# First attention of a four-part transformer kernel: reciprocals spread over the partitions by a transfer from memory instead of by TensorE products, and three banks for two in the projections' ring

## The chip, the cores and the metric

The kernel runs on one core of a Trainium2 chip. A core has five engines that run beside each other, each with its own instruction stream: TensorE (PE in the profile, its weight loads PEld) multiplies into PSUM, VectorE (DVE) and ScalarE (ACT) read PSUM and SBUF, GpSimd (POOL) works on SBUF alone, and SyncE (SP) issues transfers (DMA). ScalarE and GpSimd can issue transfers too. Engines wait for each other through semaphores. PSUM has eight banks of 128 partitions by 512 fp32 values.

The metric is the device time of one execution in microseconds (us). The kernel before was timed in 3 runs: median 1109.87 us, 1106.99 to 1110.35.

## The reference

The input is 16 sequences of 256 rows of 128 values. Four parts follow each other, each of the form x = x + f(layernorm(x)): an attention with 16 heads of 64, a feed-forward with eight experts of which each row uses two, a second attention with 16 heads of 8, and a dense feed-forward. The change touches only the first part:

```python
q = (hidden_states @ w_q).reshape(B, S, H, Dh)        # B=16, S=256, H=16, Dh=64
scores = einsum('bqhd,bkhd->bhqk', q, k) * Dh ** -0.5 + mask
attn = softmax(scores)
out = einsum('bhqk,bkhd->bqhd', attn, v).reshape(B, S, H * Dh) @ w_o
x = x + out
```

The mask lets a row attend to the 64 rows of its own segment and to the rows whose distance is a multiple of 4, so each group of rows ("block", 16 of them a sequence) needs 128 keys.

## The kernel before

Keys and values are never formed. The weights of queries and keys are multiplied once into `g_split`, those of values and output into `u_out`, and both are applied to the normalised input itself. fp32 accuracy comes from splitting a number into an fp16 high part and an fp16 rest, so one product is three matmuls (L861 to L863, L896, L913).

`attention0` works through the sequences in periods: `periods(body)` calls every engine's `body(b, n, i)` for b = -1 to 19, and every body has eight units u = 0 to 7. In body b TensorE does, unit by unit:

- `score(b, u)` (L896), six matmuls into one of two `scores` banks; ScalarE takes exp of it twice, to fp32 `prob` (L498) and to fp16 `prob_h` (L501); GpSimd subtracts them to `prob_l` (L425).
- `weigh(b, u-1)` (L913), six matmuls of these with the values' rows `comb` into the bank `wide`; ScalarE copies it to `num` (L509). One row of `num` is the softmax's denominator.
- the projections for the next sequence, which go through the bank pair `work`, called the ring: in units 0 to 2 eight query projections `project_q` (L861 to L863), each read by ScalarE (L489) and then by VectorE (L632); in units 3 to 6 eight products for the row maxima (L875), each reduced by VectorE (L637); then one transpose of the maxima (L884) and one of the input (L851). `ring_bank` (L842) lets a task start when the task before the last one in the same bank is read: with two banks it waits for task k-1 of the count `work_done`, which is the one before the previous.
- for the sequence before, b-1: `broadcast` (L917), two matmuls a unit of a 0/1 matrix `select` with the reciprocal rows `r_row` into the bank `aux`, which spread one reciprocal row over all partitions; VectorE's `normalise` (L658, instruction L666) multiplies that bank by `num` into `o`.
- `project_out` (L930), the product of `o` with `u_out` in fp32, 16 heads for each of two row tiles, cut over the units by the table `HEADS`; then VectorE adds it to x in `residual` (L671).

The denominators' way is: `move_den` (L303, SP) spreads one row of `num` over 64 partitions, `reciprocals` (L647, VectorE) inverts it (L650) and splits it into two fp16 parts (L654, L655), `move_rec` (L310, SP) puts them into rows, and `broadcast` spreads them. Each sequence does this in two halves of four units.

The order is written out by hand in the five `body` functions; nothing reorders it. SP's one queue also moves `comb` for the next sequence (16 transfers of 64 KB, L291 and L300), four `rows` transfers (L281) and the maxima's row (L321), in the order of its `body` (L324). In odd and even bodies VectorE also does parts of the router of the expert layer (L679 to L765), and in bodies 0 to 4 ScalarE issues a 1 MB transfer of zeros (L568).

## Time and profile before

| | value |
|---|---|
| median of 3 runs | 1109.87 us |
| the profiled execution's own time | 1109.05 us |
| its span (first to last instruction) | 1107.4 us |
| mean granted TensorE clock | 0.938 |
| PE busy | 934.8 us (84%) |
| PEld busy | 701.2 us (63%) |
| DVE busy | 823.1 us (74%) |
| ACT busy | 682.9 us (62%) |
| POOL busy | 495.2 us (45%) |

The page's slices show where in the program these are busy. Each digit is the busy share of 1/40 of the span, 27.7 us, in tenths; PEclk is the granted clock. The first attention is slices 2 to 18.

```profile
PE   4888999999999899995158998892499999999787
DVE  4676688888888878776147767773589888987396
ACT  3576667676666666751046666662167777777586
POOL 4353444655555564654511010013777677750142
PEclk9799999999999999997579999997569999999999
DMA  8242233222222122201232332111111111110012
```

A busy PE is not PE at its peak, since matmuls overlap: two that follow each other start closer together than one of them lasts. In the lists of single instructions the first number is the start, the second the length, and [..] the engine's idle time before it with what ended it.

### The profile page before, as it was taken

To read this page: it belongs to the slowest core of one execution; us is meant where nothing else is said; L and a number is where in the kernel's file an instruction comes from. 1 tells how busy PE (TensorE), PEld (TensorE's weight loads), DVE (VectorE), ACT (ScalarE), POOL (GpSimd) and SP (SyncE) were. 2 spreads that over 40 slices of the span, in tenths; PEclk is the share of its full clock that TensorE was granted. 3 is DMA by queue.
4 is the path that set the end of the run, shared out by engine and by line. 5 is a ranking of instruction groups with operands and counts; after the bars stand their busy time and mean duration, and the time that the engine had idled before them with its cause. 6 is when DMAs were issued, how large, how long until landed. Compare 5 with 4: busy or idle time off the path is not lost. (4 is left out here: it accounts for less than half of the span.)

```text
span 1107.4 us, 25286 instructions
## 1 busy us (share of the span) xinstructions
PE 934.8 (84%) x9152; PEld 701.2 (63%) x9152; DVE 823.1 (74%) x1905; ACT 682.9 (62%) x1320; POOL 495.2 (45%) x610
## 2 busy tenths in 40 slices
PE   4888999999999899995158998892499999999787
PEld 3577899888888888984035665562145555555455
DVE  4676688888888878776147767773589888987396
ACT  3576667676666666751046666662167777777586
POOL 4353444655555564654511010013777677750142
PEclk9799999999999999997579999997569999999999
DMA  8242233222222122201232332111111111110012
GB/s 188 53 106 53 72 80 80 55 53 55 55 48 58 41 60 48 63 12 45 60 91 81 118 104 76 53 30 38 52 50 54 48 50 48 46 42 18 1 22 56
DMA packets 104613, 65.39 MB, mean 59 GB/s; under 512 B 17715, under 2 KB 100116, under 8 KB 104496
## 3 DMA queue, kind: packets, MB, share of 16 engines
q1 hardware_dynamic: 88128, 45.46, 16.6%
q0 software_dynamic: 5760, 13.02, 4.1%
q10 hardware_dynamic: 10608, 5.37, 1.7%
q8 instruction: 70, 1.15, 0.4%
q14 instruction: 47, 0.39, 0.1%
HBM read 29.43 MB, written 18.87 MB: 44 GB/s over the span
## 5 line engine op out<-in xcount | busy, mean ns | idle before, releaser
L425 POOL TENSOR_TENSOR prob_l<-prob,prob_h 128x512 f16<-128x512 f32 x128 | 148.1, 1157 | 209.3 <-ACT prob_h L501 168.1
L1634 ACT ACTIVATE prob<-bank 128x512 f32<-128x512 f32 x256 | 148.4, 610 | 54.6 <-PE bank L1838 54.6
L1723 DVE TENSOR_REDUCE stat<-bank 128x2 f32<-128x512 f32 x256 | 164.1, 684 | 15.7 <-PE bank L1848 13.7
L498 ACT ACTIVATE prob<-bank,mask 128x512 f32<-128x512 f32 x128 | 88.1, 688 | 82.9 <-PE bank L896 79.5
L941 PE MATMUL bank<-u_out,o 128*128 128x128 f32 x1024 | 135.7, 276 | 0.0
L632 DVE TENSOR_TENSOR q<-bank,q 128x512 f16<-128x512 f32 x128 | 87.8, 688 | 60.7 <-ACT q L489 60.6
L941 PEld LDWEIGHTS bank<-u_out,o 128*128 128x128 f32 x1024 | 124.2, 192 | 1.3
L896 PE MATMUL bank<-q,xk 128*128 128x256 f16 x768 | 105.5, 274 | 5.6 <-DMA q<-m_neg 5.6
L1133 POOL DMA_DIRECT2D expert_out<-y x24 | 17.9, 745 | 180.2 <-ACT y L1200 180.2
L1266 DVE TENSOR_TENSOR hidden<-bank,gate 128x512 f32<-128x512 f32 (+1 forms) x96 | 56.3, 600 | 55.3 <-ACT gate L1183 55.1
L666 DVE TENSOR_TENSOR o<-bank,num 128x512 f32<-128x512 f32 x128 | 87.5, 683 | 8.7 <-PE bank L926 8.0
L489 ACT ACTIVATE q<-bank 128x512 f16<-128x512 f32 x128 | 76.5, 598 | 28.2 <-PE bank L863 27.3
L637 DVE TENSOR_REDUCE stat<-bank 128x4 f32<-128x512 f32 x128 | 85.4, 686 | 10.4 <-PE bank L875 9.2
L913 PE MATMUL bank<-prob_h,comb 128*128 128x256 f16 x512 | 90.8, 273 | 0.7 <-POOL prob_l L425 0.6
L501 ACT ACTIVATE prob_h<-bank,mask 128x512 f16<-128x512 f32 x128 | 87.3, 682 | 0.0
L509 ACT ACTIVATE num<-bank 128x512 f32<-128x512 f32 x128 | 77.0, 601 | 16.5 <-PE bank L913 14.2
L1838 PE MATMUL bank<-qk 32*128 32x256 f16 x512 | 79.2, 277 | 7.0 <-ACT prob L1634 6.9
L896 PEld LDWEIGHTS bank<-q,xk 128*128 128x128 f16 x768 | 74.1, 99 | 15.9 <-DMA q<-m_neg 8.0
L2229 POOL DMA_INDIRECT rows<-expert_out,take x64 | 67.8, 1059 | 30.6 <-issue 16.7
L861 PE MATMUL bank<-xk,g_split 128*128 128x256 f16 x256 | 70.9, 277 | 4.0 <-DVE q L632 2.4
L1848 PE MATMUL bank<-qk 32*128 32x256 f16 x512 | 65.1, 291 | 10.6 <-DMA qk<-low 4.4
L440 POOL DMA_INDIRECT slots<-y,put x64 | 65.7, 1026 | 18.1 <-issue 13.1
(231 smaller groups left out, 2522.9 us busy)
## 6 DMA issues: line engine op xcount, KB each, us to landing
comb<-xs SPq DMA_DIRECT2D x128, 64.0 KB, 2.1
comb<-rows SPq DMA_DIRECT2D x128, 64.0 KB, 2.3
slots<-zeros ACTq DMA_DIRECT2D x5, 1024.0 KB, 6.0
x_raw<-slots SPq DMA_DIRECT2D x7, 640.0 KB, 5.3
w_raw<-in_w SPq DMA_DIRECT2D x8, 512.0 KB, 3.5
expert_out<-y POOLq DMA_DIRECT2D x16, 256.0 KB, 3.3
rows<-xs SPq DMA_DIRECT2D x64, 32.0 KB
w_raw<-in_w SPq DMA_DIRECT2D x32, 64.0 KB, 3.4
```

Source lines behind the costliest of these rows:

```text
L425: g.tensor_tensor(prob_l[:, u % 2, :], prob[:, u % 2, :], prob_h[:, u % 2, :], ALU.subtract).then_inc(low_ready, 1)
L498: s.activation(prob[:, u % 2, :], scores[u % 2][:, :], ACT.Exp, bias=mask[:, u:u + 1], scale=SM0)
L501: s.activation(prob_h[:, u % 2, :], scores[u % 2][:, :], ACT.Exp, bias=mask[:, u:u + 1], scale=SM0).then_inc(high_ready, 1)
L632: d.tensor_tensor(q_of(par, 1, t), by_head(work[t % 2]), q_of(par, 0, t), ALU.subtract).then_inc(work_done, 1)
L637: d.tensor_reduce(stat[:, :, 2 * m:2 * m + 2].rearrange("p h a -> p a h"), work[m % 2][:, :].rearrange("p (a h k) -> p a h k", a=2, h=2), ...
L666: d.tensor_tensor(o[:, :, 64 * c:64 * c + 64].rearrange("p h (k s j) -> p k s h j", k=2, s=2)[:, :, k % 2, :, :], aux[:, :].rearrange("p ( ...
L896: last = t.matmul(bank[:, S * i:S * i + S], keys(par, kl, k), q[:, par, ql, k, :, :].rearrange("p h j -> p (h j)"), start=(i == 0 and n == ...
L913: last = t.matmul(wide[:, cols], comb[:, par, k, vl, :], parts[pl][:, cols], start=(i == 0 and n == 0), stop=(n == 2), skip_group_check=True)
L941: last = t.matmul(proj[:, P * tile:P * tile + P], o[:, h, P * tile:P * tile + P], u_out[:, h, :], start=(h == 0), stop=(h == H0 - 1))
L1634: s.activation(prob[:, h % (2 * PG1), :], scores[n % 3][:, :], ACT.Exp, scale=SM1).then_inc(prob_ready, 1)
L1723: d.tensor_reduce(stat[:, j % 2, h % PG1, h // PG1, :], bank_of("max", j, h)[:, :].rearrange("p (t k) -> p t k", t=2), AX.X, ALU.max).then ...
L1838: ins = t.matmul(scores[n % 3][:, S * c:S * c + S], pair[:, 1, P * c:P * c + P], pair[:, 0, :], start=True, stop=True)
```

## The change

The reciprocals no longer pass TensorE. They stay in fp32: after `reciprocals` (now one instruction) SP writes the 64x32 values of a half to a small DRAM tensor `recs_dram` (`rec_to_dram`), and ScalarE, when that has landed, issues one transfer that reads this 8 KB row once for every partition into `rec_all` (`move_rec`, 128 x 8 KB, 1 MB a half). `normalise` multiplies `rec_all` by `num`, so both its inputs are in SBUF. `broadcast`, `select`, `r_row` and `r_parts` are gone. The bank `aux` joins the ring, which now has three banks. To make room for the transfers' time, `reciprocals` moves one unit earlier (to units 1 and 5), `normalise` one unit later, and `project_out` uses only units 5 to 7 and 1 to 3, with a new table `HEADS`.

```diff
-HEADS = (0, 4, 7, 10, 16), (0, 4, 8, 12, 16)
+HEADS = (0, 5, 10, 16), (0, 4, 10, 16)
-    work, scores, wide, aux, proj, route = banks[0:2], banks[2:4], *banks[4:8]
+    work, scores, wide, proj, route = (*banks[0:2], banks[5]), banks[2:4], banks[4], *banks[6:8]
 # SP
-        def move_rec(b, par, half):
-            sp.wait_ge(rec_ready[half], at(b, 1, 1))
-            if past(b, 2):
-                sp.wait_ge(bc_full, at(b, UNITS, 4 * half + 4 - 2 * UNITS))
-            for hl in range(2):
-                sp.dma_start(r_row[32 * hl:32 * hl + 8, par, half, :],
-                             r_parts[64 * half:64 * half + 64, hl, :]
-                             ).then_inc(rec_moved[half], 16)
+        def rec_to_dram(b, half):
+            sp.wait_ge(rec_ready[half], b + 1)
+            if b:
+                sp.wait_ge(rec_moved[half], 16 * b)
+            sp.dma_start(recs_dram[half:half + 1, :].rearrange("a (p n) -> (a p) n", p=64),
+                         rec[64 * half:64 * half + 64, :]).then_inc(rec_out[half], 16)
 # ACT
+        def move_rec(b, half):
+            act.wait_ge(rec_out[half], 16 * (b + 1))
+            if b:
+                act.wait_ge(o_ready, UNITS * (b - 1) + 4 * half + 4)
+            act.dma_start(rec_all[:, half, :], recs_dram[half:half + 1, :].to_broadcast([P, UNITS * S])
+                          ).then_inc(rec_moved[half], 16)
...
+                if u == 7 and attends:
+                    move_rec(b, 0)
+                if u == 3 and is_in(b, 1, B + 1):
+                    move_rec(b - 1, 1)
 # DVE
         def reciprocals(b, half):
-            chain.link(d.reciprocal(rec[rows, :], den[rows, :]))
-            ...
-            chain.link(d.tensor_copy(r_parts[rows, 0, :], rec[rows, :]))
-            d.tensor_tensor(r_parts[rows, 1, :], rec[rows, :], r_parts[rows, 0, :], ALU.subtract
-                            ).then_inc(rec_ready[half], 1)
+            if b:
+                dve.wait_ge(rec_out[half], 16 * b)
+            d.reciprocal(rec[rows, :], den[rows, :]).then_inc(rec_ready[half], 1)
         def normalise(b, par, k):
-            dve.wait_ge(bc_full, at(b, UNITS, k + 1))
             if k % 4 == 0:
+                dve.wait_ge(rec_moved[k // 4], 16 * (b + 1))
...
-                            aux[:, :].rearrange("p (k h j) -> p k h j", k=2, h=H0),
+                            rec_all[:, k // 4, 512 * (k % 4):512 * (k % 4) + 512].rearrange(
+                                "p (k h j) -> p k h j", k=2, h=H0),
...
-                if before:
-                    normalise(b - 1, 1 - n, u)
+                if u == 0 and second:
+                    normalise(b - 2, n, UNITS - 1)
+                if u and before:
+                    normalise(b - 1, 1 - n, u - 1)
 # PE
         def ring_bank(b, k):
-            pe.wait_ge(work_done, ring(b, k - 1))
-            return work[k % 2]
+            if ring(b, k - 2) > 0:
+                pe.wait_ge(work_done, ring(b, k - 2))
+            return work[k % 3]
-                if before:
-                    broadcast(b - 1, 1 - n, u)
-                if u < 4:
-                    if second:
-                        project_out(b - 2, u + 4)
-                elif u > 4:
-                    if before:
-                        project_out(b - 1, u - 4)
+                if 1 <= u < 4 and second:
+                    project_out(b - 2, 1, u - 1)
+                if u > 4 and before:
+                    project_out(b - 1, 0, u - 5)
-                if u == 4 and before:
-                    project_out(b - 1, 0)
```

Where TensorE's work stands in units 4 and 5 of an even body, before (L896 opens a unit, L926 is the broadcast, L913 `weigh`, L941 `project_out`):

```order
L896 MATMUL bank<-q,xk 128x256 x6
L875 MATMUL bank<-xk,q 128x128 x4
L926 MATMUL bank<-r_row,select 128x256 x2
L875 MATMUL bank<-xk,q 128x128 x4
L913 MATMUL bank<-prob_h,comb 128x256 x2
L913 MATMUL bank<-prob_l,comb 128x256
L913 MATMUL bank<-prob_h,comb 128x256 x2
L913 MATMUL bank<-prob_l,comb 128x256
L875 MATMUL bank<-xk,q 128x128 x4
L941 MATMUL bank<-u_out,o 128x128 x4
L896 MATMUL bank<-q,xk 128x256 x6
L875 MATMUL bank<-xk,q 128x128 x4
```

The same place now (L898 opens a unit, L915 is `weigh`):

```order
L898 MATMUL bank<-q,xk 128x256 x6
L877 MATMUL bank<-xk,q 128x128 x8
L915 MATMUL bank<-prob_h,comb 128x256 x2
L915 MATMUL bank<-prob_l,comb 128x256
L915 MATMUL bank<-prob_h,comb 128x256 x2
L915 MATMUL bank<-prob_l,comb 128x256
L877 MATMUL bank<-xk,q 128x128 x4
L898 MATMUL bank<-q,xk 128x256 x6
L877 MATMUL bank<-xk,q 128x128 x8
```

The two broadcast matmuls are gone, and so is this unit's part of the output projection, so unit 4 holds only scores, maxima and `weigh`.

VectorE in units 4 and 5 of an even body, before, up to the next unit's normalise (L666; L637 is a maxima reduction, L711 to L714 are the router's):

```order
L637 TENSOR_REDUCE stat<-bank 128x2x2
L666 TENSOR_TENSOR o<-bank,num 128x2x16x16
L637 TENSOR_REDUCE stat<-bank 128x2x2
L711 TENSOR_REDUCE den<-ex 128x4
L712 TENSOR_SCALAR den<-den 128x4
L713 RECIPROCAL rec<-den 128x4
L714 TENSOR_TENSOR pr<-ex,rec 128x32
L637 TENSOR_REDUCE stat<-bank 128x2x2
L666 TENSOR_TENSOR o<-bank,num 128x2x16x16
L621 TENSOR_SCALAR xn<-X,meanvar,rstd 128x127 x2
L644 TENSOR_SCALAR m_neg<-bank 16x256
L650 RECIPROCAL rec<-den 64x32
```

And now (L664 is normalise, L639 a reduction, L654 the reciprocal):

```order
L639 TENSOR_REDUCE stat<-bank 128x2x2
L664 TENSOR_TENSOR o<-rec_all,num 128x2x16x16
L639 TENSOR_REDUCE stat<-bank 128x2x2
L654 RECIPROCAL rec<-den 64x32
L710 TENSOR_REDUCE den<-ex 128x4
L711 TENSOR_SCALAR den<-den 128x4
L712 RECIPROCAL rec<-den 128x4
L713 TENSOR_TENSOR pr<-ex,rec 128x32
L639 TENSOR_REDUCE stat<-bank 128x2x2
L664 TENSOR_TENSOR o<-rec_all,num 128x2x16x16
L623 TENSOR_SCALAR xn<-X,meanvar,rstd 128x127 x2
L646 TENSOR_SCALAR m_neg<-bank 16x256
```

The reciprocal stands ahead of the next input's normalisation and of the maxima's row, and the normalise reads two SBUF tensors.

ScalarE's last unit of an even body now has the 1 MB transfer ahead of its copy of `num` (L488 and L491 are the two exps, L499 the copy):

```order
L488 ACTIVATE prob<-bank,mask 128x512
L491 ACTIVATE prob_h<-bank,mask 128x512
L507 DMA rec_all<-recs 128x2048
L499 ACTIVATE num<-bank 128x512
L474 ACTIVATE xs<-xn 128x2x128
```

Before, nothing stood between L501 and L509 there.

## Rows read from the trace of the kernel before

**Rows 1.** Groups by line, 0 to 660 us: count | busy, mean ns | idle before
```profile
L666 DVE TENSOR_TENSOR o<-bank,num 128x512 f32<-128x512 f32 x128 | 87.5, 683 | 8.7 <-PE bank L926 8.0
...
L655 DVE TENSOR_TENSOR r_parts<-rec,r_parts 64x32 f16<-64x32 f32 x32 | 7.2, 226 | 1.1
```

**Rows 2.** Busy time by stretch: start:end length, engines' busy, clock, DMA share, GB/s
```profile
231.55:261.80 30.25, 28.01 (x269) 24.78 (x267) 27.09 (x78) 19.65 (x35) 14.99 (x17) 1.00 0.19 44
261.80:289.99 28.19, 28.19 (x274) 26.19 (x272) 22.89 (x53) 20.18 (x37) 18.25 (x22) 1.00 0.25 61
231.55:467.96 236.41, 225.15 (x2154) 203.97 (x2152) 199.18 (x511) 159.77 (x288) 132.38 (x148) 1.00 0.22 52
```

**Rows 3.** PE in order of time: a broadcast and the matmul behind it
```profile
303.65 0.38 PE L926 MATMUL bank<-r_row,select 128*128 128x256 f16 x2
303.87 0.27 PE L861 MATMUL bank<-xk,g_split 128*128 128x256 f16 x1
```

**Rows 4.** GpSimd and VectorE in order of time: a small two-input instruction, twice
```profile
235.31 1.16 POOL L425 TENSOR_TENSOR prob_l<-prob,prob_h 128x512 f16<-128x512 f32 x1 [2.77 <-ACT prob_h L501]
235.59 0.92 DVE L722 TENSOR_TENSOR equal<-pr,p_top 128x32 f32<-128x32 f32 x1
...
241.18 0.19 DVE L722 TENSOR_TENSOR equal<-pr_rest,p_top 128x32 f32<-128x32 f32 x1
```

**Rows 5.** The same, normalise beside prob_l, an odd body
```profile
246.65 0.68 DVE L666 TENSOR_TENSOR o<-bank,num 128x512 f32<-128x512 f32 x1
246.67 1.16 POOL L425 TENSOR_TENSOR prob_l<-prob,prob_h 128x512 f16<-128x512 f32 x1 [1.75 <-ACT prob_h L501]
...
249.61 1.17 POOL L425 TENSOR_TENSOR prob_l<-prob,prob_h 128x512 f16<-128x512 f32 x1 [1.78 <-PE bank L913]
249.62 0.69 DVE L666 TENSOR_TENSOR o<-bank,num 128x512 f32<-128x512 f32 x1
```

**Rows 6.** PE in order of time, body 15: scores of a unit, their weigh
```profile
476.49 0.82 PE L896 MATMUL bank<-q,xk 128*128 128x256 f16 x6
...
479.92 0.39 PE L913 MATMUL bank<-prob_h,comb 128*128 128x256 f16 x2
```

**Rows 7.** The page's transfers: count, size, us from issue to landing
```profile
slots<-zeros ACTq DMA_DIRECT2D x5, 1024.0 KB, 6.0
...
w_raw<-in_w SPq DMA_DIRECT2D x8, 512.0 KB, 3.5
...
den<-num SPq DMA_DIRECT2D x32, 8.0 KB, 2.0
```

**Rows 8.** SP's queue in order of time: eight issues beside zeros, and alone
```profile
108.17 7.22 SPq L300 DMA_DIRECT2D comb<-rows  x8
108.30 0.55 ACTq L568 DMA_DIRECT2D slots<-zeros  x1
...
311.33 5.16 SPq L300 DMA_DIRECT2D comb<-rows  x8
```

**Rows 9.** In order of time: unit 3's prob_l, unit 5's normalise
```profile
280.23 1.15 POOL L425 TENSOR_TENSOR prob_l<-prob,prob_h 128x512 f16<-128x512 f32 x1 [1.50 <-ACT prob_h L501]
...
286.29 0.68 DVE L666 TENSOR_TENSOR o<-bank,num 128x512 f32<-128x512 f32 x1
```

**Rows 10.** The same: unit 7's prob_l, unit 1's normalise of the next body
```profile
264.99 1.15 POOL L425 TENSOR_TENSOR prob_l<-prob,prob_h 128x512 f16<-128x512 f32 x1 [3.07 <-ACT prob_h L501]
...
272.23 0.68 DVE L666 TENSOR_TENSOR o<-bank,num 128x512 f32<-128x512 f32 x1
```

**Rows 11.** In order of time: the last sequence's second half
```profile
497.88 0.35 DVE L650 RECIPROCAL rec<-den 64x32 f32<-64x32 f32 x1
...
501.68 0.69 DVE L666 TENSOR_TENSOR o<-bank,num 128x512 f32<-128x512 f32 x1 [0.51 <-PE bank L926]
...
505.50 0.69 DVE L666 TENSOR_TENSOR o<-bank,num 128x512 f32<-128x512 f32 x1 [0.49 <-PE bank L926]
...
511.26 0.42 DVE L674 TENSOR_TENSOR X<-X,bank 128x256 f32<-128x256 f32 x1 [1.90 <-PE bank L941]
```

70 lines of the change are left out of this document (25 added, 45 removed).

## The prediction, made before the changed kernel had run

> **What bounds the kernel now.** Read the page's slices first: the first attention ends near 505 us of a span of 1107.4, and the change touches nothing behind it. Then read the busy time by stretch, cut at the transpose of the maxima (L884), which every body has once [rows 2]. An odd body (231.55 to 261.80) takes 30.25 us: PE is busy 28.01 of it and DVE 27.09, so DVE is busy 90%. In the even body behind it (28.19 us) PE has no gap at all, and DVE is busy 22.89. The eight bodies to 467.96 take 236.41, 29.55 each. So the first attention has two bounds in turn: PE in even bodies and in the units of the query projections, DVE in the later units of odd bodies, where the router's small instructions stand between the maxima reductions.
>
> **The TensorE work that goes.** A broadcast is two matmuls. The next matmul starts 303.87 - 303.65 = 0.22 us later [rows 3], which is its price, not the 0.38 of its row. Eight a body are 1.76 us, for 16 sequences 28.2 us. That is the ceiling of the gain while only PE counts. The moved output projection has the same 32 products a sequence, so it costs nothing in sum, but it empties unit 4. A unit can't be as short as one likes: from a unit's scores to the same scores' `weigh` lie two exps, the subtraction on GpSimd and their hand-overs, 479.92 - 476.49 = 3.43 us [rows 6]. Unit 4 now holds six matmuls of scores, three maxima products and six of `weigh`, at 0.11 us for 256 columns (half of the broadcast's pitch) and 0.055 for 128: 0.66 + 0.66 + 0.66 = 1.98 us. Unit 5 then brings 0.66 of scores and 0.44 of maxima before `weigh(4)`: 1.98 + 1.10 = 3.08 from score to weigh, 0.35 less than 3.43. I take 0.5 us a body of waiting for that and for delays of GpSimd's subtraction (below); bounds 0 and 1.5.
>
> An even body thus gains 1.76 - 0.5 = 1.26 from PE, less what a late transfer takes (below, about 0.1): 1.2 us.
>
> **VectorE.** The two instructions L654 and L655 go, each on 32 values: L655 takes 0.226 us [rows 1], and I count L654 the same less a little, 0.43 a half, 0.87 a body. Normalise keeps its size. It read PSUM and SBUF, 0.683 us; now it reads two SBUF tensors. That is not the same, and the trace shows it on a small instruction of the router with two SBUF inputs: L722 takes 0.19 us when GpSimd is quiet and 0.92 when it starts within a `prob_l`, which began at 235.31 and ended at 236.47; L722 ended at 236.51, just behind it [rows 4]. The Trainium skill states this as a rule, in "SBUF — State Buffer", section "Who interferes with whom": "A DVE instruction with two SBUF inputs contends with a GpSimd instruction that reads SBUF", and whichever issues first holds the shared interface for its whole length. It speaks against this change, and the trace agrees on DVE's side.
>
> Where would normalise meet `prob_l`? Before, the two start almost together, unit by unit: 246.65 and 246.67, 249.62 and 249.61 [rows 5]. I counted the 17 normalises from 230.66 to 286.29, taking a blocked one to start when the other ends. In the odd body four come behind a running `prob_l` and would wait 3.3 us in sum. In the even body normalise comes first or alone, and `prob_l` would be pushed back, about 4 us over both bodies, at most 0.68 a time, which the distance to `weigh` mostly absorbs. Phases will shift, so I take this count as it stands. Bounds: none at all (if nothing collides), and eight collisions of 0.9 us a body, 7.2.
>
> Odd body: DVE was busy 27.09 of 30.25. It loses 0.87 and gains 3.3, giving 29.5. Two of the four collisions lie in the query units, where DVE had idle time anyway. The third bank lets PE run one task further ahead, which removes part of PE's 30.25 - 28.01 = 2.24 of idle time, but does nothing for a busy DVE. I take 29.75, a gain of 0.5 us. Bounds: 28.3 (PE's 28.01 less 1.76 plus 2 of idle time), and 33 (seven more of waiting, less what was idle).
>
> Bodies 2 to 14 are seven even and six odd ones: 7 x 1.2 + 6 x 0.5 = 11.4 us gained.
>
> **The transfers.** Each half now goes den, reciprocal, DRAM, 1 MB broadcast. No row shows a read of one DRAM row by 128 partitions. The nearest by size is the zeros, also 1 MB on ScalarE's queue, beside SP's `comb` transfers: 6.0 us from issue to landing. 512 KB of weights take 3.5, and 8 KB 2.0 [rows 7], so by those two 1 MB would take 2.0 + 2 x 1.5 = 5.0. I take 6.0; bounds 5.0 and, if reading one DRAM row from 16 engines halves the rate behind the first 2 us, 10. The Trainium skill's page "DMA: Bandwidth & Descriptors", section "Anatomy of one DMA — SWDGE (gpsimd) path", fits 2.0 us plus bytes by 436 GB/s. That would be an estimated 4.4 us for 1 MB, nobody would wait, and an even body would gain the full 1.26; the zeros' row is slower and I go by it.
>
> Who waits? The second half's transfer is issued behind unit 3's exps, normalise 4 stands in unit 5. In the even body that is from 280.2 to 286.29, 6.1 us [rows 9], and shorter by what units 3 to 5 gain. The first half's goes from unit 7 to unit 1: 265.0 to 272.23, 7.2 us, less about 0.9 for the shorter unit 0 [rows 10]. So 6.0 just fits, and 0.1 to 0.3 a body is lost in even bodies. A landing of 7 would hold DVE 1 us twice a body, and everything queued behind normalise with it: the next reductions or query halves, then PE through the ring.
>
> SP's queue: `rec_to_dram` stands where `move_rec` stood for the second half, but its reciprocal comes a unit earlier (about 3 us) and it is one issue instead of two. The twelve `comb` issues behind it start 3 to 4 us sooner. That is needed, for `den` of the next half must land a unit earlier too. Eight `comb` issues take 5.16 us alone and 7.22 beside 1 MB of zeros [rows 8]; now every body has such a megabyte there, so 2 of the 3 to 4 us are given back. In bodies 1 to 4 the zeros come on top, another 2 us, and `den` is late for DVE's unit 5. I charge 2.5 us for the four together (0 to 8). ScalarE issues two transfers a body at 0.55 [rows 8], in units where it waits for PE anyway: nothing, unless DRAM writes land late, for `num` is queued behind that wait.
>
> **The end.** In body 16 nothing covers the chain any more. Before: reciprocal at 497.88, normalise 4 at 501.68, normalise 7 at 505.50, x updated at 511.26 [rows 11]. Now: 0.35 reciprocal, 0.3 to issue and 2.0 to land in DRAM, 6.0 of transfer, then four normalises without PE between them, 0.6 apart: 497.88 + 8.65 + 1.8 + 0.7 = 509.0 against 506.2. The reciprocal itself stands behind normalise 0, which waits for the first half's megabyte, some 1 us later than its broadcast was. Then one row tile of the projection, 16 products of 0.223 = 3.6 us, nothing left to hide it: 509.0 + 1.0 + 3.6 = 513.6, and weights for the next layer (768 KB) travel beside. I take 515.3, 4 us later (2 to 7). The routers' last steps all follow x, so this comes in full.
>
> **Sum.** -11.4 + 2.5 + 4 = -4.9 us. Against the profiled execution's own 1109.05 this gives 1104.1. That execution lies 0.8 below the median of the three runs; I leave it, forecast 1104.
>
> **Rivals.**
> - PE is all that counts (17%): collisions fall apart as phases shift, transfers land in 5. Then 15 bodies gain 1.76, 26.4, plus some of the odd bodies' idle time, less 4 at the end: 1109 - 22.4 = 1086 or 1087. For: no PE gap in the even body. Against: DVE's 90% in odd ones.
> - The collisions decide (23%): normalise and `prob_l` both wait for ScalarE and PE of the same unit, so they keep meeting, also in even bodies. With 3.3 us in every body the even one's DVE stands at 22.89 - 0.87 + 3.3 = 25.3, still under PE, but odd bodies get one or two more collisions, 0.9 each: +0.5 us for odd, 0.8 gained in even ones. 7 x 0.8 - 6 x 0.5 = 2.6 gained, less 6.5: 1113. Sometimes same, sometimes slower.
> - The megabyte is late (20%): the broadcast lands in 7 to 8. DVE waits 1 us or more at normalise 0 and 4 of each body; if 0.6 of it reaches PE, 30 halves x 1 x 0.6 = 18 us on top of 1104: 1122. It decides from about 6.5 us of landing, where the windows of 6.1 and 7.2 less the gain are used up. For: two times the traffic of the zeros' bodies. Against: the zeros themselves landed in 6.0.
> - The ring brings more than I grant it, or nothing: inside the forecast's own range.
>
> **How the numbers follow.** Forecast 40%, own range 1097 to 1109. About 0.3%, 3.3 us, is what can be told from no change: faster is below 1106.5, slower above 1113.2. The forecast gives 0.31 faster, 0.09 same; the first rival 0.17 faster; the collisions 0.03, 0.11 and 0.09; the late megabyte 0.02 same and 0.18 slower. Sum: 0.51, 0.22, 0.27. The range goes from 1087 to 1120.
>
> **What would show it.** Normalise rows well over 0.68 us with a `prob_l` ending just before their end, and `prob_l` rows over 1.18: collisions. Idle time of DVE before normalise ended by a transfer: a late megabyte; its median landing decides 5, 6 or 7. Even bodies near 27.0, odd ones near 29.75. PE waiting at `weigh` for `prob_l` in unit 5. From the last reciprocal to the update of x 17 us instead of 13.4. The forecast is wrong if even and odd bodies both shrink by 1.5 or more, or if either grows.

## The result: slower by 1.65%, and the profile after

The changed kernel takes 1127.62 us (median of 4 runs, 1125.31 to 1129.67), the kernel before 1109.8 beside it. The ratio is 1.0165, 95% interval 1.0141 to 1.0188: 18 us slower, where 1104 had been forecast. The time lies outside the range of 1087 to 1120.

From the page of the profiled execution: the span, the busy time, three groups and two transfers.

```profile
span 1126.2 us, 24701 instructions
...
PE 917.6 (81%) x8896; PEld 685.6 (61%) x8896; DVE 837.1 (74%) x1841; ACT 678.0 (60%) x1320; POOL 507.7 (45%) x606
...
L415 POOL TENSOR_TENSOR prob_l<-prob,prob_h 128x512 f16<-128x512 f32 x128 | 159.1, 1243 | 200.0 <-ACT prob_h L491 199.1
...
L664 DVE TENSOR_TENSOR o<-rec_all,num 128x512 f32<-128x512 f32 x128 | 114.1, 893 | 10.3 <-DMA rec_all<-recs 10.2
...
L639 DVE TENSOR_REDUCE stat<-bank 128x4 f32<-128x512 f32 x128 | 85.0, 681 | 18.0 <-PE bank L877 17.7
...
rec_all<-recs ACTq DMA_DIRECT2D x32, 1024.0 KB, 5.0
comb<-rows SPq DMA_DIRECT2D x128, 64.0 KB, 3.8
```

Normalise, now L664, went from a mean of 683 ns [rows 1] to 893, 26.6 us more on VectorE in all, though it is the same size. The reductions beside it kept 681. The megabyte lands in 5.0 us in the median and VectorE waited only 10.2 us for it in the whole program.

The same stretches as in [rows 2], an odd body, an even one and eight together, cut at the transpose of the maxima (L886 now):

```profile
236.67:267.69 31.02, 26.21 (x250) 23.25 (x250) 28.57 (x74) 19.59 (x35) 14.54 (x16) 1.00 0.38 108
267.69:297.65 29.96, 27.25 (x256) 24.57 (x256) 25.96 (x49) 20.00 (x37) 20.52 (x21) 1.00 0.45 130
236.67:481.02 244.35, 215.26 (x2025) 192.34 (x2025) 216.97 (x480) 158.33 (x288) 139.61 (x147) 0.99 0.41 119
```

Read the second and the fourth number of each row. TensorE's busy time fell by 9.9 us over eight bodies (225.15 to 215.26), as it should, and VectorE's rose by 17.8 (199.18 to 216.97). The even body lost its character: TensorE was busy for all of its 28.19 us before, now for 27.25 of 29.96. Eight bodies take 7.9 us more. Where the 18.8 us of the two spans come from: 5.1 up to the first of these cuts (236.67 against 231.55), 7.9 in these eight bodies, and 6.7 from 481.02 to the last routing transfer; what follows that is the same to 0.9 us.

How a body loses time shows best in one chain of delays, in order of time, in the last units of the even body 330 to 360:

```profile
353.23 1.00 POOL L430 DMA_INDIRECT slots<-y,put  x1 [0.16 <-issue]
...
353.96 1.49 DVE L611 TENSOR_SCALAR var_eps<-meanvar 128x2 f32<-128x2 f32 x1
...
354.24 1.18 POOL L415 TENSOR_TENSOR prob_l<-prob,prob_h 128x512 f16<-128x512 f32 x1
...
356.44 1.28 PE L929 MATMUL bank<-u_out,o 128*128 128x128 f32 x10
...
357.58 1.22 DVE L711 TENSOR_SCALAR den<-den 128x4 f32<-128x4 f32 x1
357.59 1.16 POOL L415 TENSOR_TENSOR prob_l<-prob,prob_h 128x512 f16<-128x512 f32 x1
...
360.01 0.39 PE L886 MATMUL bank<-ident,stat 128*16 128x128 f32 x2 [2.29 <-DVE stat L639]
...
361.60 0.38 ACT L465 ACTIVATE xk<-bank 128x256 f16<-128x256 f32 x1 [4.08 <-PE bank L853]
```

Two instructions on 2 and 4 columns, each with a single tensor as input, took 1.49 and 1.22 us beside a `prob_l` and ended within 0.05 us of its end. The first had started 0.28 us ahead of it, while GpSimd was still busy with the issue of an indirect transfer (L430, to 354.23). The shortest L611 of the program takes 0.169 us. They delay the reductions behind them, TensorE waits 2.29 us for the last maxima in its queue, and ScalarE, in order, waits 4.08 for the transposed x.

In the first bodies the same wait starts another way and costs twice. In order of time, and then two stretches of 2 to 3 us out of it:

```profile
108.40 1.28 PE L929 MATMUL bank<-u_out,o 128*128 128x128 f32 x10
...
111.40 0.34 DVE L654 RECIPROCAL rec<-den 64x32 f32<-64x32 f32 x1 [2.59 <-DMA den<-num]
...
112.34 0.39 PE L886 MATMUL bank<-ident,stat 128*16 128x128 f32 x2 [2.66 <-DVE stat L639]
```
```profile
109.68:112.34 2.66, 0.00 (x1) 0.00 (x0) 0.94 (x3) 0.00 (x0) 0.54 (x1) 1.00 0.02 4
114.00:116.00 2.00, 2.00 (x11) 1.69 (x10) 1.14 (x3) 1.83 (x5) 0.00 (x0) 0.50 0.39 107
```

The reciprocal, a unit earlier now, waits 2.59 us for `den` (whose transfer was issued at 105.30, right behind the `comb` issues), a reduction waits behind it, and TensorE stands idle for 2.66 us. Then the granted clock (the last but two of a row) falls from 1.00 to 0.50, that is from 2.4 to 1.2 GHz, for some 3.5 us. Between 40 and 236 us VectorE waited 10.5 us for `den`, in the kernel before 3.5. Summed over stretches of 10 us from 30 to 440, (1 - clock) x 10 comes to 13.6 us of full speed that was not granted, in the kernel before 6.6; one such fall is 1.7. "Clock lost", below, is this sum. Not every gap is followed by a fall: the eight bodies of the table have seven gaps of 2.3 to 2.5 us before the transposed maxima, and a single fall, behind the one at 295.4 (their row has 0.99). So nearly all of the clock lost lies in the first bodies: up to 236 us it is some 5.3 us more than in the kernel before, about the 5.1 us that they lost.

### The profile page after: what moved, and what is told of

Same layout as the page of the kernel before. It is cut to its first block and busy times, and to the rows that moved or that the text cites. A ratio compares the mean times of both kernels' runs of the same rounds, so it can differ in the third digit from the quotient of the medians.

```text
span 1126.2 us, 24701 instructions
## 1 busy us (share of the span) xinstructions
PE 917.6 (81%) x8896; PEld 685.6 (61%) x8896; DVE 837.1 (74%) x1841; ACT 678.0 (60%) x1320; POOL 507.7 (45%) x606
## 5 line engine op out<-in xcount | busy, mean ns | idle before, releaser
L415 POOL TENSOR_TENSOR prob_l<-prob,prob_h 128x512 f16<-128x512 f32 x128 | 159.1, 1243 | 200.0 <-ACT prob_h L491 199.1
L488 ACT ACTIVATE prob<-bank,mask 128x512 f32<-128x512 f32 x128 | 88.2, 689 | 78.7 <-PE bank L898 76.9
L929 PEld LDWEIGHTS bank<-u_out,o 128*128 128x128 f32 x1024 | 127.5, 200 | 10.5 <-DVE o L664 7.4
L664 DVE TENSOR_TENSOR o<-rec_all,num 128x512 f32<-128x512 f32 x128 | 114.1, 893 | 10.3 <-DMA rec_all<-recs 10.2
L898 PE MATMUL bank<-q,xk 128*128 128x256 f16 x768 | 107.4, 277 | 1.7 <-DMA q<-m_neg 1.7
L639 DVE TENSOR_REDUCE stat<-bank 128x4 f32<-128x512 f32 x128 | 85.0, 681 | 18.0 <-PE bank L877 17.7
L915 PE MATMUL bank<-prob_h,comb 128*128 128x256 f16 x512 | 93.8, 279 | 4.9 <-POOL prob_l L415 3.7
L491 ACT ACTIVATE prob_h<-bank,mask 128x512 f16<-128x512 f32 x128 | 87.6, 685 | 0.0
L499 ACT ACTIVATE num<-bank 128x512 f32<-128x512 f32 x128 | 77.2, 603 | 16.1 <-PE bank L915 15.4
L1820 PE MATMUL bank<-qk 32*128 32x256 f16 x512 | 79.2, 277 | 7.0 <-ACT prob L1616 6.9
L898 PEld LDWEIGHTS bank<-q,xk 128*128 128x128 f16 x768 | 75.2, 100 | 10.7 <-DMA q<-m_neg 2.1
L430 POOL DMA_INDIRECT slots<-y,put x64 | 69.1, 1080 | 18.1 <-issue 13.0
L1310 PE MATMUL bank<-xT,w 128*128 128x512 f16 (+1 forms) x192 | 67.6, 352 | 6.9 <-DVE hidden L1248 5.7
```

The costliest lines, as they stand in the source:

```text
L415: g.tensor_tensor(prob_l[:, u % 2, :], prob[:, u % 2, :], prob_h[:, u % 2, :], ALU.subtract).then_inc(low_ready, 1)
L488: s.activation(prob[:, u % 2, :], scores[u % 2][:, :], ACT.Exp, bias=mask[:, u:u + 1], scale=SM0)
L491: s.activation(prob_h[:, u % 2, :], scores[u % 2][:, :], ACT.Exp, bias=mask[:, u:u + 1], scale=SM0).then_inc(high_ready, 1)
L639: d.tensor_reduce(stat[:, :, 2 * m:2 * m + 2].rearrange("p h a -> p a h"), work[(R_MAX + m) % 3][:, :].rearrange("p (a h k) -> p a h k", a ...
L664: d.tensor_tensor(o[:, :, 64 * c:64 * c + 64].rearrange("p h (k s j) -> p k s h j", k=2, s=2)[:, :, k % 2, :, :], rec_all[:, k // 4, 512 * ...
L898: last = t.matmul(bank[:, S * i:S * i + S], keys(par, kl, k), q[:, par, ql, k, :, :].rearrange("p h j -> p (h j)"), start=(i == 0 and n == ...
```

## The experiments

Eighteen kernels ran. The theories: *collisions* (VectorE beside GpSimd's subtraction), *transfers* (the megabyte), and from the second group on *layout* (where the heads of the output projection and the normalises stand). Medians of different groups are compared through their ratio to the kernel before, which ran beside each group at 1108.5 to 1111.3; 0.1% is 1.1 us.

### The third bank, normalise's operand, the transfers

**Two banks again**: the ring as before, all else as changed.

```
-            return work[k % 3]
+            return work[k % 2]
```

> The changed kernel with the ring back at two banks (the freed bank lies unused); all else as changed. It splits the two halves of the change. Collisions theory (normalise and GpSimd's subtraction now block each other, VectorE sets the pace): the third bank only lets TensorE run further ahead of a late VectorE, so the time stays within 4 us of the changed kernel's 1127.6, 1126 to 1132. Transfers theory (the megabyte a half is what costs): the same. If the third bank were worth something, this would be 8 us or more slower, above 1136.

1130.88, ratio 1.0205 (1.0159 to 1.0251). The third bank is worth some 0.4% by this, which is within the uncertainty of the two ratios and so not shown.

**The normalise's operand in PSUM**: the same with two banks, and a constant in the free bank in the place of `rec_all` (the megabytes are moved and not read).

```
-                            rec_all[:, k // 4, 512 * (k % 4):512 * (k % 4) + 512].rearrange(
+                            banks[5][:, :].rearrange("p (k h j) -> p k h j", k=2, h=H0),
```

> As the run with two banks, but normalise multiplies num by a constant that lies in the unused PSUM bank instead of by rec_all; every wait and every transfer stays (the megabytes are moved and not read, so the output is not the reference's). VectorE's instruction has one SBUF input again, as before the change. Collisions theory: normalise rows back at 0.68 us, none stretched; steady bodies at 27.5 to 28.7 us instead of 30.5; the time falls by 20 to 30 us against the two-bank run, to 1098 to 1110; what is left against a full gain is the late end. Transfers theory: the megabytes are still moved and waited for, so it stays at 1122 to 1130.

1131.28, ratio 1.0199 (1.0156 to 1.0242). Normalise is back at 680 ns and `prob_l` at 1157, and nothing is gained. As far as it concerned normalise alone, the collisions theory fell here; what this kernel still hid is found with its counterpart at the end of the next group.

**The kernel before with normalise reading SBUF** (`flat`, a constant, for `aux`; the broadcasts still run).

```
-                            aux[:, :].rearrange("p (k h j) -> p k h j", k=2, h=H0),
+                            flat[:, :].rearrange("p (k h j) -> p k h j", k=2, h=H0),
```

> The kernel before, with one change: normalise multiplies num by a constant tile in SBUF instead of by the bank that the broadcasts fill. Broadcasts, transfers and all waits stay (output not the reference's). Collisions theory: this alone makes the kernel before slower, by 8 to 20 us, to 1118 to 1130, with normalise rows stretched beyond 0.75 us and odd bodies longest. Transfers theory: no megabyte moves here, so it stays within 3 us of 1109.8.

1122.2, ratio 1.0109 (1.0063 to 1.0155); normalise 856 ns, `prob_l` 1297. Where one operand lies, with nothing else changed, costs 1.1%.

**No transfers**: the changed kernel without the write to DRAM and the megabyte (`rec_all` holds a constant).

```
-            act.dma_start(rec_all[:, half, :], recs_dram[half:half + 1, :].to_broadcast([P, UNITS * S])
-                          ).then_inc(rec_moved[half], 16)
```

> The changed kernel without its transfers: neither the write of the reciprocals to DRAM nor the megabyte broadcast is issued; rec_all holds a constant and normalise waits for the reciprocals only (output not the reference's). Both inputs of normalise stay in SBUF. Collisions theory: steady bodies stay at 30 to 30.7 us; gained are the end (some 7 to 9 us from the last reciprocal to the update of x) and 1 to 3 us in the first bodies, so 1115 to 1120. Transfers theory: everything comes back and the saved TensorE work shows, 1085 to 1100.

1112.57, ratio 1.0029 (1.0006 to 1.0052): the transfers cost 1.36%, 15 us, uncertain by some 4, and more than the collisions theory had left for them. But the steady bodies did not move, 31.0 and 29.9 us as before. By the two profiled executions (11.4 us apart) 3.9 lie before the last maxima, in the first bodies, and 8.7 in the tail.

### Layout, and GpSimd's reads

**The order alone, in the kernel before**: broadcasts, normalises and reciprocals in their new units, heads packed, broadcasts and two banks kept.

```
-                if before:
-                    broadcast(b - 1, 1 - n, u)
+                if u == 0 and second:
+                    broadcast(b - 2, n, UNITS - 1)
+                if u and before:
+                    broadcast(b - 1, 1 - n, u - 1)
...
-HEADS = (0, 4, 7, 10, 16), (0, 4, 8, 12, 16)
+HEADS = (0, 5, 10, 16), (0, 4, 10, 16)
```

> The kernel before, with only the order of the change: the eight broadcasts and normalises of a sequence one unit later, the reciprocals one unit earlier, and the projection into the output taken out of units 0 and 4 (head groups 5, 5, 6 in units 5 to 7 and 4, 6, 6 in units 1 to 3). The broadcasts by products, their VectorE reads of PSUM, the two banks and SyncE's transfers stay, so there is no transfer of a megabyte, no collision of normalise with GpSimd, and nothing is saved on TensorE. Layout theory (the heads moved out of the VectorE-bound half of a pair into the TensorE-bound half, and normalise beside other work, eat the saving): 1120 to 1135, and the half from the transposes to the first maxima product grows from 16.9 us to 17.5 or more. Collisions theory (normalise against GpSimd's subtraction is what makes the changed kernel slow): 1105 to 1112, as before. Transfers theory (the megabyte's landing, at the start and the end): 1105 to 1112 as well.

1132.59, ratio 1.0194 (1.0166 to 1.0221). No megabyte, no normalise on two SBUF tensors, and yet as slow as the changed kernel.

**The packed heads alone, in the kernel before**: the second half of that diff, with `project_out` called in units 1 to 3 and 5 to 7.

> The kernel before with one thing of the change alone: the output projection taken out of units 0 and 4, its heads in groups of 5, 5, 6 (units 5 to 7) and 4, 6, 6 (units 1 to 3). The broadcasts, the normalises and the reciprocals stay in their units. Layout theory in the form that the heads are what costs (spreading them again gave the changed kernel 13 us): 1118 to 1128, nearly the 1132 of the whole order. If the later normalises are what costs: 1108 to 1114.

1118.0, ratio 1.0063 (1.0040 to 1.0086), the lower end of what was expected. The six bodies of 177.97 us in the kernel before take 183.99 here, as long as in the changed kernel. The kernel before, then this one:

```profile
261.80:439.77 177.97, 168.95 (x1617) 152.99 (x1615) 149.99 (x388) 119.93 (x216) 99.65 (x112) 1.00 0.22 52
```
```profile
263.17:447.16 183.99, 175.37 (x1616) 155.29 (x1614) 150.16 (x387) 120.36 (x216) 99.61 (x111) 0.97 0.21 50
```

So moving the 32 products, their number unchanged, costs 1.0 us a body. It is not a price of the place alone. An even body went from 28.19 us to 28.67, with TensorE busy throughout. An odd one went from 30.24 to 32.64; one of them, here and then at the same place in the kernel before:

```profile
316.14 1.16 POOL L425 TENSOR_TENSOR prob_l<-prob,prob_h 128x512 f16<-128x512 f32 x1 [1.63 <-ACT prob_h L501]
316.15 1.17 DVE L609 TENSOR_SCALAR var_eps<-meanvar 128x2 f32<-128x2 f32 x1
...
320.27 0.40 PE L875 MATMUL bank<-xk,q 128*128 128x128 f16 x4 [1.95 <-DVE stat L637]
```
```profile
291.84:324.48 32.64, 29.76 (x269) 25.84 (x267) 27.58 (x79) 19.71 (x35) 14.62 (x17) 0.95 0.18 41
```
```profile
314.18 0.17 DVE L609 TENSOR_SCALAR var_eps<-meanvar 128x2 f32<-128x2 f32 x1
...
317.86 0.40 PE L875 MATMUL bank<-xk,q 128*128 128x128 f16 x4 [1.26 <-DVE stat L637]
```

With the heads moved, the two-column variance (L609 here) stands beside a subtraction and takes 1.17 us, TensorE is idle for 1.95 us before the maxima's products in place of 1.26, and behind that the granted clock falls (0.95 over this body). In the six bodies it falls three times, some 5 of the 6.0 us. Place, collision and clock are not separated by this run; the kernel before with packed heads and without GpSimd's reads was not tried.

The whole order cost 14 us more, and its six bodies took no longer (184.38 us); it lost them earlier, in the first bodies (the cut that ends body 7 comes at 276.35, here at 263.17). Between 40 and 236 us its VectorE waited 13.4 us for `den`, here 4.1, and the clock lost is 15.3 us against 10.3. That points to the reciprocals' earlier unit; moving the reciprocals alone was not tried.

**The heads spread, in the changed kernel**: 6, 6, 2, 2 in units 5, 6, 7, 0 and 2, 2, 6, 6 in units 1 to 4.

```
-HEADS = (0, 5, 10, 16), (0, 4, 10, 16)
+HEADS = (0, 6, 12, 14, 16), (0, 2, 4, 10, 16)
...
-                if u == 3 and second:
+                if u == (3 if b == 17 else 4) and second:
                     residual(b - 2)
...
+                if u == 0 and second:
+                    project_out(b - 2, 0, 3)
...
-                if 1 <= u < 4 and second:
+                elif 1 <= u < 5 and second:
```

> The changed kernel with the 32 heads of the output projection spread over all eight units again, most of them where VectorE is the bound: 6, 6, 2, 2 heads in units 5, 6, 7 and 0, and 2, 2, 6, 6 in units 1 to 4; all else stays (three banks, the transfers, normalise from SBUF). Layout theory: the steady pairs get back the 0.3 to 1 us a body that the packed heads cost, 1112 to 1122. Collisions theory: nothing changes in VectorE's operations, 1125 to 1130. Transfers theory: 1125 to 1130.

1114.92, ratio 1.0035 (1.0011 to 1.0058): 1.3% back, with normalise at 884 ns as before. Six bodies take 175.85 us, in the changed kernel 184.30. The update of x (`residual`) had to move a unit later with the heads, and L611 hardly meets the subtraction any more: its longest takes 0.55 us, where it took 1.50. So the 1.3% are the worth of both together, and every kernel with spread heads below has both.

**GpSimd reads nothing**, in the changed kernel, and then in the kernel before as its counterpart (the low halves of the weights are left out of the result).

```
-            g.tensor_tensor(prob_l[:, u % 2, :], prob[:, u % 2, :], prob_h[:, u % 2, :],
-                            ALU.subtract).then_inc(low_ready, 1)
+            chain.link(g.memset(prob_l[:, u % 2, :], 0.0))
+            g.memset(prob_l[:, u % 2, :], 0.0).then_inc(low_ready, 1)
```

> The changed kernel, but GpSimd fills the low half of the weights with zeros by two memsets in a row where it subtracted two tiles in SBUF, so that it reads nothing there (the low halves of the weights are left out of the result); waits, signals and all other instructions stay, normalise from SBUF and the three banks too. To be read against the kernel before with the same edit, since the memsets may be shorter than the subtraction. Collisions theory: mean of normalise back to about 690 ns, and the difference between changed and before falls from +18 us to between -5 and +5. Layout theory: normalise back to 690 ns too, but the difference stays at +10 to +18. Transfers theory: it stays at +12 to +18.

> The kernel before with the same edit: GpSimd fills the low half of the weights with zeros by two memsets (the low halves are left out of the result). It is the run that the changed kernel with this edit is read against. Normalise reads PSUM here, so no theory has a collision to take away; what may change is the 1157 ns of the subtraction on the way from the exponential to the weights' products. All theories: 1095 to 1110.

The changed kernel: 1099.66, ratio 0.9906 (0.9877 to 0.9935), 2.6% or 29 us faster than with the reads. The kernel before: 1104.85, ratio 0.9934 (0.9905 to 0.9964), 0.7% faster. The two memsets take 2 x 0.53 us, close to the subtraction's 1.16, so what goes is most of the sharing (a memset still holds the smallest operations, see below). With it gone the steady bodies gain what they were computed to gain. Six bodies, first of the counterpart, then of the changed kernel:

```profile
259.53:434.06 174.53, 167.88 (x1616) 153.16 (x1614) 141.40 (x388) 119.61 (x216) 94.23 (x160) 1.00 0.22 53
```
```profile
257.31:424.48 167.17, 158.37 (x1518) 144.35 (x1519) 135.44 (x364) 117.60 (x216) 94.64 (x160) 1.00 0.44 130
```

7.36 us in six bodies, 1.23 a body. In the two profiled executions the change is 10.5 us ahead at the last maxima and 6.8 at the end of the program; over all runs it is 0.9906 against 0.9934, and these intervals overlap. The same six bodies of the changed kernel with the reads:

```profile
267.69:451.99 184.30, 161.80 (x1518) 144.54 (x1518) 164.00 (x364) 118.75 (x216) 105.15 (x111) 0.99 0.41 118
```

The same 364 instructions kept VectorE busy for 164.00 us there and for 135.44 here: 4.8 us a body were waiting inside instructions. In the kernel before it was 1.4 already (149.99 against 141.40), though its expectation had seen no collision there.

**The same with two banks**, once with `rec_all` and once with the constant in PSUM.

> The changed kernel with GpSimd's subtraction replaced by two memsets (the low halves of the weights are left out of the result), which ran at 1099.7, now also with the ring back at two banks. It asks why the kernel with two banks and the normalise's constant in PSUM stayed at 1131 although its normalises took 680 ns again. If the third bank is what lets the freed VectorE time count: 1112 to 1125. If the collisions of GpSimd with the smaller VectorE operations were what kept that one slow, and the bank is worth the 3 us it was worth before: 1098 to 1106.

> The kernel with two banks and normalise's constant in PSUM (1131.3, normalise 680 ns) without GpSimd's reads (two memsets; the low halves of the weights are left out of the result). Its transfers, waits and order stay. If the small operations that still met the subtraction (the 2-column variance of L611 has a median of 1169 ns there and 172 ns in the changed kernel) kept it slow: 1105 to 1112, as the same kernel with the constant in SBUF (1108.7). If two banks with this order are slow whatever meets: 1122 to 1131.

1108.72, ratio 0.9980 (0.9959 to 1.0001), between its two expected ranges, and 1104.41, ratio 0.9961 (0.9941 to 0.9982). This explains the first PSUM kernel: 1.0199 with GpSimd's reads and 0.9961 without, though its normalises never collided. The small operations did; the memsets' 0.1 us less than the subtraction is the other difference, and in the kernel before both together were worth 0.7%. The rows of the two-column variance in it, with the reads and without (duration in ns min/median/max):

```profile
L611 DVE TENSOR_SCALAR var_eps<-meanvar x16: 169/1169/1477, 4.6 to 448.7; 128x2 f32<-128x2 f32 x16
```
```profile
L611 DVE TENSOR_SCALAR var_eps<-meanvar x16: 168/516/774, 4.6 to 426.1; 128x2 f32<-128x2 f32 x16
```

What still holds it there is the memset: its first four instances take 0.17 us, with nothing of GpSimd beside them, and the twelve behind them all start beside a memset or just ahead of one and end within 0.03 us of it. One of them:

```profile
111.49 0.52 POOL L415 MEMSET prob_l<- 128x512 f16 x1 [0.96 <-ACT prob_h L491]
111.53 0.51 DVE L611 TENSOR_SCALAR var_eps<-meanvar 128x2 f32<-128x2 f32 x1
```

The third bank is worth 0.7% without the reads. Whether that is more than the 0.4% with them, these runs don't show.

### Towards a faster kernel, and how the causes add

**The last megabyte in quarters**: spread heads, and for the last sequence's second half four transfers of 256 KB with a semaphore each.

```
+                for j in range(4):
+                    act.dma_start(rec_all[:, half, 512 * j:512 * j + 512],
+                                  recs_dram[half:half + 1, 512 * j:512 * j + 512].to_broadcast([P, 512])
+                                  ).then_inc(rec_last[j], 16)
```

> The changed kernel with the heads spread over eight units (1114.9), and for the last sequence's second half the megabyte as four transfers of 256 KB with a semaphore each, so that each of its four normalises waits for its own quarter. In the trace of the spread heads that transfer is issued at 498.7, lands at 506.4, and the normalise waits 7.0 us. Transfers theory: the first quarter lands in about 3 us, the last projection starts 2 to 4 us earlier, 1110 to 1113. If the transfer waits on the engines' shared queues with the loads of the second attention's weights that are issued at the same time, its quarters come no earlier: 1114 to 1116.

1112.01, ratio 1.0010 (0.9989 to 1.0031), against 1.0035 without: the intervals overlap, so its worth is not shown. Normalise 4 of that half came 6.8 us after the first quarter's issue, where it had come 7.8 us after the whole one's.

**Normalise first**: the same, and normalise ahead of the unit's first low half or reduction on VectorE.

```
-                beside(u, slice(0, 1))
                 if u == 0 and second:
                     normalise(b - 2, n, UNITS - 1)
                 if u and before:
                     normalise(b - 1, 1 - n, u - 1)
+                beside(u, slice(0, 1))
```

> The same with normalise ahead of the unit's first reduction or low half on VectorE, in place of behind it: another moment against GpSimd's subtraction. It is a try for a faster version and tells which order collides less. Collisions theory: the mean of normalise tells it, 893 ns behind; with 700 to 750 the time is 1100 to 1108, with 880 to 1000 it is 1112 to 1120.

1102.01 (1097.81 to 1106.41, 6 runs), ratio 0.9908 (0.9868 to 0.9948). This one computes everything and beats both kernels. In order of time, normalise (L675 here) now slips in just ahead of the subtraction, or just behind it:

```profile
370.55 0.68 DVE L675 TENSOR_TENSOR o<-rec_all,num 128x512 f32<-128x512 f32 x1
...
371.09 1.16 POOL L416 TENSOR_TENSOR prob_l<-prob,prob_h 128x512 f16<-128x512 f32 x1 [2.93 <-ACT prob_h L492]
```

The same kind of place in the changed kernel, the two of them started together:

```profile
336.54 1.75 DVE L664 TENSOR_TENSOR o<-rec_all,num 128x512 f32<-128x512 f32 x1
336.55 1.17 POOL L415 TENSOR_TENSOR prob_l<-prob,prob_h 128x512 f16<-128x512 f32 x1
```

Its odd and its even body take 28.24 and 27.23 us (339.65 to 367.89 and to 395.12), with VectorE busy for 25.91 and 22.47.

**Normalise first with the heads packed**, with and without GpSimd's reads.

> The changed kernel with one edit: normalise ahead of the unit's first low half or reduction on VectorE, the heads packed as they are. Collisions theory (the order is what matters, since normalise then meets GpSimd's subtraction less): normalise's mean falls from 893 to 700 to 760 ns and the time to 1108 to 1118. Heads theory (packed heads decide): 1120 to 1128, with normalise's mean down all the same.

> The changed kernel with normalise first and with GpSimd's subtraction replaced by two memsets (the low halves of the weights are left out of the result). The same kernel with normalise behind ran at 1099.7. Collisions theory: with no reads of GpSimd there is nothing to collide with, and the order is worth nothing, 1096 to 1103. If the order helps for its own sake (projections' low halves and maxima are less urgent than normalise): 1085 to 1094; if it hurts for its own sake, 1104 to 1112.

1132.31, ratio 1.0210 (1.0180 to 1.0241), and 1115.36, ratio 1.0059 (1.0037 to 1.0080). Both expectations failed upwards. Normalise fell to 727 and 685 ns, and the kernel did not follow: with the packed heads the order by itself costs 1.5% even without GpSimd's reads (0.9906 to 1.0059). Much of that goes with the clock. The same 190 us in both, without the reads, normalise behind and then first:

```profile
260.00:450.00 190.00, 181.20 (x1742) 165.44 (x1741) 152.25 (x397) 135.15 (x249) 110.54 (x185) 1.00 0.46 134
```
```profile
260.00:450.00 190.00, 176.17 (x1629) 160.77 (x1627) 148.22 (x391) 127.75 (x236) 108.26 (x171) 0.96 0.41 123
```

The granted clock is 0.96 in place of 1.00; the clock lost to 440 us is 20.7 against 10.2, and 25.5 for packed heads with normalise first and the reads. Why TensorE has more and longer gaps in this order was not traced, so this corner stays open.

**The spread kernels without GpSimd's reads**, normalise first and behind.

> The fastest kernel so far (heads spread, normalise first, the last megabyte in quarters, 1102.0) without GpSimd's reads (two memsets; the low halves of the weights are left out of the result). Its normalises take 726 ns in the mean, its subtractions 1221. Collisions theory: little is left to collide, so it gains no more than the kernel before did from this edit (6 us), 1095 to 1102. If the smaller operations (2 to 16 us in all over VectorE) still decide: 1085 to 1094.

> The changed kernel with the heads spread, normalise behind and the last megabyte in quarters (1112.0), without GpSimd's reads (two memsets; the low halves of the weights are left out of the result). If the two causes add: collisions cost 28 us in the packed kernel and so here too, 1082 to 1090. If each hides the other (the packed heads leave no slack in which a stretched operation could lie): collisions cost 8 to 15 us here, 1095 to 1104.

1092.79, ratio 0.9867 (0.9834 to 0.9900), and 1092.88, ratio 0.9843 (0.9815 to 0.9870). The first time lies in the range for small operations that still decide, while the two ratios, 0.9908 and 0.9867, are no further apart than the kernel before and its own counterpart. The two intervals overlap: the order is worth nothing that shows here, so what it gave the spread kernel (1.0%) was the avoided collisions. The second time lies between its ranges, 1082 to 1090 if the two causes added and 1095 to 1104 if each hid the other. All eight corners as ratios to the kernel before:

| heads | normalise | with GpSimd's reads | without | cost of the reads |
|---|---|---|---|---|
| packed | behind (the change) | 1.0165 | 0.9906 | 2.6% |
| packed | first | 1.0210 | 1.0059 | 1.5% |
| spread | behind | 1.0010 | 0.9843 | 1.7% |
| spread | first | 0.9908 | 0.9867 | 0.4% |

(The spread ones have the last megabyte in quarters and the update of x a unit later.) The causes do not add: packing costs 0.6 to 3.0% depending on the row, the reads 0.4 to 2.6%. The last 0.4% is not clear of noise, its intervals overlap; by the medians alone it would be 0.8%. Whether collisions still cost this kernel anything is open.

**More even heads** in the fastest kernel: 5, 5, 3, 3 and 3, 3, 5, 5.

> The fastest kernel (1102.0: spread heads, normalise first, quarters) with the heads more even: 5, 5, 3, 3 in units 5, 6, 7 and 0, and 3, 3, 5, 5 in units 1 to 4, in place of 6, 6, 2, 2 and 2, 2, 6, 6. If it is enough that no unit is empty: 1099 to 1105. If the units 3 to 6 must have most of them: 1105 to 1115.

1110.21, ratio 1.0007 (0.9986 to 1.0029). One head moved out of each full unit takes back 1%, of which the clock lost (19.2 against 12.2 us) would be more than half. That no unit is empty is not enough. The units 3 to 6 have 24 heads in the fastest kernel, 20 here, 18 in the kernel before and 16 in the changed one.

## Why the prediction was wrong, step by step

- **TensorE's saving**: there, and spent elsewhere. 1.76 less 0.5 was to leave 1.26 in an even body, with 0.5 gained in an odd one. Without the reads the six bodies gave 1.23 each in the mean. That the two figures are so close is luck: most of it came in the odd bodies, and the 0.5 was charged for a wait, not for the place of the products.
- **"The moved output projection ... costs nothing in sum, but it empties unit 4"**, charged at 0.5 us: the first failed step. The products' number was kept and their place was treated as free. The prediction had itself read that in odd bodies the units of the query products are bound by TensorE and the later ones, with the maxima, by VectorE, and in even bodies all of them by TensorE. Packing moved heads from the second (18 to 16 of 32, none in unit 4) into the first (14 to 16), where TensorE has no time. In the kernel before the packing cost 1.0 us a body, with the collision and the falls of the clock that came with it; in the changed one spreading, with the update of x a unit later, gave 1.4 back. A better step would have added up the loads of the two halves, not of the whole body.
- **Collisions**: the mechanism and the rule of the Trainium skill ("SBUF — State Buffer", "Who interferes with whom") held for normalise, and the count failed in even bodies. Counted were 3.3 us in an odd body and none on VectorE in an even one. In the bodies of [rows 2] VectorE spent 8.64 and 7.43 us in normalises, in the kernel before 5.46 in each: 3.2 us more in the odd body, as counted, and 2.0 in the even one. L611 (1.49 us for 0.17) and L711 (1.22) add 2.4 there. Once the 0.87 us that went are taken off, VectorE's busy time rose by 2.4 us in the odd body and by 3.9 in the even one. The count used the phases of before, while the change itself moved every normalise by a unit; the prediction said that phases shift and took the count as it stood. And it looked only for two-input instructions. Being short, L611 and L711 looked harmless, but they stand in chains (variance, square root on GpSimd, x, its transposes). The kernel before had shown that one input is enough, in a row that the prediction did not use (the shortest L688 takes 0.17 us):

```profile
315.11 1.16 POOL L425 TENSOR_TENSOR prob_l<-prob,prob_h 128x512 f16<-128x512 f32 x1 [2.58 <-ACT prob_h L501]
...
315.56 0.73 DVE L688 TENSOR_SCALAR var_eps<-meanvar 128x4 f32<-128x4 f32 x1
```
- **Bodies 2 to 14, -11.4 us**: became +7.9 in the eight bodies measured, where about -7 had been forecast. That is the result of the two steps above, which the experiments cannot split into two sums, since each makes the other worse.
- **The clock**: no term of the sum, though the change made TensorE wait at new places. Clock lost went from 6.6 to 13.6 us up to 440 us, nearly all of the difference in the first bodies, behind gaps of TensorE of 1.9 to 2.8 us. In the steady bodies six of seven gaps of 2.3 to 2.5 us had no fall behind them.
- **The transfers in steady bodies**: nobody waits, right. 70 normalises from 240 to 500 us waited 0.7 us in all; the landing was 5.0, the lower bound, not 6.0. The rival of the late megabyte came near the time, by another way.
- **Bodies 1 to 4, +2.5** and **the end, +4**: together 6.5 us of the sum, measured 15 by taking the transfers away. By that pair 3.9 of the 5.1 us that the first bodies lost in all come from the transfers; without them VectorE still waited 7.1 us for `den`. The prediction had seen that `den` must come a unit earlier, and counted 3 to 4 us of room on SyncE's queue; the fall of the clock behind a miss it did not count. The tail was mis-sized, in order of time:

```profile
509.26 0.35 DVE L654 RECIPROCAL rec<-den 64x32 f32<-64x32 f32 x1 [0.68 <-DMA den<-num]
...
511.32 0.33 ACTq L507 DMA_DIRECT2D rec_all<-recs  x1
...
519.59 0.69 DVE L664 TENSOR_TENSOR o<-rec_all,num 128x512 f32<-128x512 f32 x1 [6.37 <-DMA rec_all<-recs]
...
523.61 0.69 DVE L664 TENSOR_TENSOR o<-rec_all,num 128x512 f32<-128x512 f32 x1
524.35 2.08 PE L929 MATMUL bank<-u_out,o 128*128 128x128 f32 x8 [7.17 <-DVE o L664]
...
531.02 0.42 DVE L673 TENSOR_TENSOR X<-X,bank 128x256 f32<-128x256 f32 x1 [4.20 <-PE bank L929]
```

From the last reciprocal to the update of x lie 21.8 us; before it was 13.4 [rows 11], and 17 had been named. The megabyte took 8.3 from issue to normalise, not 6.0, beside the next layer's weights (issued from 510.14 on). The four normalises took 4.7 with router steps between them. And the projection took 6.7 us, not 3.6, after TensorE had stood idle for 7.17:

```profile
524.30:531.00 6.70, 6.63 (x38) 6.38 (x38) 1.26 (x7) 0.00 (x0) 0.00 (x0) 0.58 0.01 2
```

The granted clock of that stretch is 0.58 of full speed, near the lower of TensorE's two levels.
- **The rivals**: "the collisions decide", at 1113, named a right mechanism, and priced it too low for want of the small operations. No rival had the layout or the clock.

## What to carry to other kernels

Before moving work between units, add up each engine's load in each stretch with its own bound; a move that keeps the sum of a period can still cost a per cent, and in the tables of head counts tried here it was worth 0.6 to 3%, some of it through collisions and gaps that the move itself brought about. Where an operand moves from PSUM to SBUF, or operations shift against GpSimd's, list every VectorE instruction that touches only SBUF, the two-column ones too, and look at the order of starts in the new schedule, not in the old; replacing GpSimd's reads by writes is a cheap run that prices nearly all collisions at once. When an off-path transfer replaces work, price the first and the last iterations by themselves; and wherever TensorE gets a new gap of 2 to 3 us, look at the granted clock behind it.

## What the runs showed of the hardware

- A VectorE instruction on 128x2 with one SBUF input, 0.169 us alone, took 1.08 to 1.17 us when it started just behind a GpSimd subtraction of two SBUF tensors (1.16 us), and 1.47 to 1.50 when it had started beside GpSimd's issue of an indirect transfer ahead of the subtraction. A reduction and a low half reading PSUM stayed at 681 to 685 ns. With GpSimd only writing (memsets of 0.53 us), normalise, with two SBUF inputs, had a mean of 689 ns. The small one-input instruction was still held: in the PSUM kernel it took 0.51 us beside a memset and ended within 0.03 us of it.
- TensorE's granted clock fell from 1.00 to 0.50 behind an idle time of 2.66 us (at 109.68) and came back some 3.5 us later; over the 6.7 us behind 7.17 us of idling in the tail it was 0.58. In the kernel before with packed heads it fell behind idle times of 1.95 us, and in the changed kernel it stayed at 1.00 behind six of seven idle times of 2.3 to 2.5 us between 237 and 481 us: the length of the gap alone did not decide it.
- GpSimd's subtraction is stretched as well, from a mean of 1157 to 1243 ns, and to 1297 in the kernel before with the operand in SBUF.
- One 8 KB row of DRAM read by 128 partitions, 1 MB in SBUF, lands in 5.0 us in the median; beside 768 KB of other loads its first reader started 8.3 us after the issue. The eight bodies' traffic rose from 52 to 119 GB/s, and the 64 KB `comb` transfers from `rows` land in 3.8 us, in the kernel before in 2.3.
